# A decoder layer on one core: the 4-bit weight quantisation moved from a stage of its own into self-attention

**Profiler page.** How to read it: one execution, slowest core, us unless ns; L and a number is a source line. 1 busy time by engine, 2 the same in 40 slices (tenths; PEclk the granted TensorE clock), 3 DMA queues, 4 the chain that set the end, 5 groups by cost and what they waited for, 6 DMA issues and landing times. The chain is left out here.

```text
span 1757.0 us, 34305 instructions
## 1 busy us (share of the span) xinstructions
PE 1538.9 (88%) x13780; PEld 929.9 (53%) x13780; DVE 1326.9 (76%) x1962; ACT 822.6 (47%) x1350; POOL 196.1 (11%) x157
## 2 busy tenths in 40 slices
PE   5878999999999999999999778999996348999376
PEld 3555665666665666666666333454442245566133
DVE  4787878768776878787787428788876996576996
ACT  3556455555555454555464217666662463221211
POOL 0000000000000000000000004322223691121000
PEclk9999999999999999999999888999997568999698
DMA  5110202002101102020010020000004440000000
GB/s 165 33 40 15 76 28 70 21 26 77 36 20 63 41 15 76 27 76 15 22 56 2 1 69 10 9 9 9 6 6 164 138 134 23 0 0 1 6 19 24
DMA packets 77086, 71.54 MB, mean 41 GB/s; under 512 B 13633, under 2 KB 59457, under 8 KB 76945
## 3 DMA queue, kind: packets, MB, share of 16 engines
q1 hardware_dynamic: 72960, 55.28, 10.1%
q0 software_dynamic: 3840, 14.10, 2.6%
q10 hardware_dynamic: 144, 0.16, 0.0%
HBM read 61.80 MB, written 7.73 MB: 40 GB/s over the span
## 5 line engine op out<-in xcount | busy, mean ns | idle before, releaser
L561 PE MATMUL OB<-o,aT 128*128 128x512 f16 x1536 | 340.7, 382 | 8.4 <-DVE o L389 8.4
L561 PEld LDWEIGHTS OB<-o,aT 128*128 128x128 f16 x1536 | 151.2, 99 | 193.5 <-issue 14.8
L561 PE MATMUL PJ<-w,XT 128*128 128x128 f16 x3072 | 184.7, 221 | 6.0 <-ACT lk_swap L277 6.0
L561 PEld LDWEIGHTS PJ<-w,XT 128*128 128x128 f16 x3072 | 179.5, 99 | 15.4 <-ACT lk_swap L277 8.5
L561 PE MATMUL PJ<-XT,w 128*128 128x512 f16 x768 | 174.0, 383 | 7.1 <-issue 4.8
L277 ACT ACTIVATE lv<-PJ 128x512 f16<-128x512 f32 x64 | 38.1, 596 | 279.1 <-PE PJ L561 279.1
L934 POOL TENSOR_TENSOR x_CS<-x_ctx,x_CS 64x512 f16<-64x512 f32 x16 | 19.2, 1203 | 1049.1 <-ACT x_CS L822 1047.9
L561 PEld LDWEIGHTS PJ<-XT,w 128*128 128x128 f16 x768 | 73.2, 99 | 94.1 <-issue 11.8
L495 DVE TENSOR_TENSOR s_sb<-S,const 128x512 f32<-128x512 f32 x64 | 41.2, 685 | 73.5 <-PE S L673 73.5
L1949 PE MATMUL f_YB<-wd_ffn,f_hT 128*128 128x512 f16 (+1 forms) x264 | 68.9, 427 | 22.2 <-DVE f_hT L1839 22.2
L928 POOL TENSOR_TENSOR x_qs<-x_qs,x_qsum 128x1024 f32<-128x1024 f32 x32 | 60.9, 1904 | 186.0 <-DVE x_qsum L1007 186.0
(11 more groups left out here) (235 smaller groups left out, 3061.1 us busy)
## 6 DMA issues: line engine op xcount, KB each, us to landing
w_raw<-w_q SPq DMA_DIRECT2D x32, 256.0 KB, 2.7
w_raw<-w_lv SPq DMA_DIRECT2D x32, 256.0 KB, 3.5
o_raw<-w_o SPq DMA_DIRECT2D x8, 1024.0 KB, 5.8
o_raw<-w_lo SPq DMA_DIRECT2D x8, 1024.0 KB, 8.2
scratch<-p_rows SPq DMA_DIRECT2D x20, 256.0 KB, 2.0
X<-x SPq DMA_DIRECT2D x8, 256.0 KB, 6.1
kv_raw<-w_k SPq DMA_DIRECT2D x8, 256.0 KB, 4.1
kv_raw<-w_v SPq DMA_DIRECT2D x8, 256.0 KB, 5.1
```

The source lines that it names most:

```text
L561: last = nc.tensor.matmul(out, lhs(a), rhs(b), start=(n == 0), stop=(n == 3 * len(pairs) - 1))
```

**Starting point.**

| | before |
|---|---|
| median of three executions | 1753.72 us (1751.91 to 1754.03) |
| the profiled execution, its own time | 1759.06 us |
| its span in the profile | 1757.0 us |
| mean granted TensorE clock | 0.937 of full |
| busy: TensorE, VectorE, ScalarE, GpSimd | 1538.9, 1326.9, 822.6, 196.1 us |

**Computes.**

```python
# x: (16, 64, 512) f32; 32 query heads, 8 key heads of 128; hidden width I = 1376; ri_* = index vectors
x = x + attn(layernorm(x), w_q, w_k, w_v, w_o, w_lq, w_lk, w_lv, w_lo)   # causal, and latent keys and values
x = x + cross_attn(layernorm(x), ctx, ctx, Wq, Wk, Wv, Wo, bo, g)
x = x + ffn(layernorm(x), w_gate, w_up, w_down, ri_in, ri_mid)

def int4_block_qdq(w):                      # blocks of 16 along the last axis
    s = max(max(abs(wb), axis=-1) / 7.0, 1e-08)
    return round(clip(wb / s, -8.0, 7.0)) * s
def quant_w(w, reorder_index, select_num):
    wr = w[:, reorder_index]                # then the last 128 columns a second time
    return int4_block_qdq(concatenate([wr[:, :n], wr[:, n:], wr[:, n:]], axis=1))
Wg, Wu, Wd = quant_w(w_gate, ri_in, 128), quant_w(w_up, ri_in, 128), quant_w(w_down, ri_mid, 128)
gate, up = A @ Wg.T * g, A @ Wu.T * g       # A, g = fp8 quantised activations
h = silu(gate) * up
y = Am @ Wd.T * gm                          # Am, gm = fp8 quantised h
```

**Patch.** All 34 units are quantised during self-attention, two at a time (a pair; 17 pairs, one in every second head and the last behind the last head). For a pair GpSimd gathers the rows from DRAM straight into a buffer of the pair (eight gathers of 128 rows of 128 numbers, six for the two narrow pairs of w_down; the host hands the weights over in column blocks), TensorE transposes at the end of an even head into the two PSUM banks that the probabilities use, VectorE finds the scales and reciprocals at the start of the odd head, and ScalarE copies the pair out of PSUM ahead of its exponential, so that the banks are free. GpSimd now makes both products and the low halves, ScalarE adds and subtracts the rounding number in two passes, and GpSimd stores to DRAM and starts the gathers of the next pair only then. The loops over the head groups are unrolled. The gathers by `ri_mid` move into cross-attention, two behind each batch's normalisation on GpSimd. The weight stage keeps the transposes back, with eight PSUM banks where there were four, and loads w_down's halves from DRAM.

```diff
+PAIRS = [Pair(p) for p in range(Pair.COUNT)]      # 11 of w_gate/w_up rows, 6 of w_down; d.tiles: 4 (or 3) row tiles
...
+        @block.gpsimd                              # attention_phase
...
+            def gather(p):
+                d = PAIRS[p]
+                if p >= 1:
+                    pool.wait_ge(u_lo, p)
+                for u in range(2):
+                    for k, i in enumerate(d.tiles):
...
+                        pool.indirect_dma_start(out=out, out_offset=None, in_=table[:, :],
+                                                in_offset=bass.IndirectOffsetOnAxis(ap=idx, axis=0)).then_inc(u_in, 16)
+            def store(p):
...
+                pool.wait_ge(u_lo, p + 1)
...
+            gather(0)
+            for p, d in enumerate(PAIRS):
+                pool.wait_ge(rec_ready, p + 1)
+                pool.wait_ge(u_copied, p + 1)
+                for u in d.parts:
+                    ins = nc.gpsimd.tensor_tensor(d.columns(unit_w, u), d.columns(unit_w, u), d.spread(u_rec, u), ALU.mult)
+                ins.then_inc(u_ratio, 1)
+                pool.wait_ge(u_whole, p + 1)
+                for u in d.parts:
+                    ins = nc.gpsimd.tensor_tensor(d.columns(unit_w, u), d.columns(unit_w, u), d.spread(u_scale, u), ALU.mult)
+                ins.then_inc(u_quant, 1)
+                pool.wait_ge(u_hi, p + 1)
+                nc.gpsimd.tensor_tensor(unit16[0:d.n, :, 1, 0:d.w], unit_w[0:d.n, :, 0:d.w], unit16[0:d.n, :, 0, 0:d.w],
+                                        ALU.subtract).then_inc(u_lo, 1)
+                store(p)
+                if p + 1 < len(PAIRS):
+                    gather(p + 1)
...
         @block.scalar                              # body, head n
...
+                    if n % 2:
+                        unit_copy(n // 2)          # PSUM to unit_w, 128 x 1024
                     act.wait_ge(shifted, n + 1)
                     nc.scalar.activation(s_sb[:, :, :], s_sb[:, :, :], ACT.Exp, scale=SCALE).then_inc(exp_done, 1)
...
                         take(base, k + 5, lv[:, (h + 1) % 2, 0, 4:8, :], 1 / WS)
+                    if n % 2:
+                        unit_round(n // 2)         # two passes over unit_w
                     for j in range(4):
                         act.wait_ge(b_full, n * 4 + j + 1)
                         hi_of(head_slots(0, j // 2, g, a, j % 2), pairs(AB[j]), 1 / PS).then_inc(a_hi, 1)
...
+                    if n % 2:
+                        unit_high(n // 2)
+            for it in range(ITERS):
+                body(it, it == ITERS - 1)
+            unit_copy(HEADS // 2)
+            unit_round(HEADS // 2)
+            unit_high(HEADS // 2)
...
         @block.vector
+                    if n % 2:
+                        unit_scales(n // 2)        # largest of each block, scale, reciprocal; ahead of the scores
...
         @block.tensor
                     pe.wait_ge(p_ready, n + 1)
+                    if n % 2:
+                        pe.wait_ge(u_copied, n // 2 + 1)
...
+                    if n % 2 == 0 or n == HEADS - 1:
+                        unit_transposes((n + 1) // 2)   # behind the products with the values; waits for u_in
...
         @block.gpsimd                              # cross_phase
+            for n in range(3, BATCH):
+                norm(n, n % 2, 0)
+                norm(n, n % 2, 1)
+                gather_rows(pool, range(2 * (n - 3), min(2 * (n - 2), 2 * FT)))
...
         # weight_phase
+        BACK = [(m, i) for m in range(2) for i in range(FT)] + [(2, i) for i in range(FT)]
...
+                if b >= NB:                        # NB = 8
+                    pe.wait_ge(b_dve if b % 2 else b_act, (b - NB) // 2 + 1)
...
-            for j in range(NQ):
-                n, w, dst = shape_of(j)
-                act.wait_ge(a_read, j + 1)
-                r = ratio[0:n, j % RING, 0:w]
-
-                nc.scalar.activation(r, r, ACT.Copy, scale=WS, bias=ROUND).then_inc(rounded, 1)
-                if j >= 1:
-                    high(j - 1)
```

More of the change, by code:

```diff
@@ L21 @@
 HALF = 512
+FF = 1376
+FT = -(-FF // P)
+QB16 = 16
+TINY = 1e-8
+ROUND = 1.5 * 2.0 ** 23
 ALU = mybir.AluOpType
@@ L100, in layernorm_stats, with rows_of, blocks, spread @@
     return layernorm_finish(chain, nc, st, mv, rs)
-def attention_phase(nc, X, const, const_in, x_loaded, x_in, w_q, w_k, w_v, w_o, w_lq, w_lk, w_lv, w_lo, sem):
+def rows_of(i):
+    return min(P, FF - i * P)
+def blocks(ap):
+    return ap.rearrange("p (b e) -> p b e", e=QB16)
+def spread(scales, parts, n):
+    return scales.unsqueeze(2).to_broadcast([parts, n, QB16])
+class Pair:
+    ROWS = FT
+    COUNT = FT + 6
+    def __init__(self, p):
+        self.down = p >= FT
+        if self.down:
+            self.c, self.o = (p - FT) // 2, 2 * ((p - FT) % 2)
+            self.tiles = range(4 * self.c, min(4 * self.c + 4, FT))
+            self.n, self.w = P, min(DM, FF - DM * self.c)
+        else:
+            self.i, self.tiles = p, range(KT)
+            self.n, self.w = rows_of(p), DM
+        self.loads = 2 * len(self.tiles)
+        self.parts = [slice(0, 2)] if self.w == DM else [slice(0, 1), slice(1, 2)]
+    def columns(self, buf, u):
+        return buf[0:self.n, u, 0:self.w].rearrange("p u (b e) -> p (u b) e", e=QB16)
+    def per_block(self, buf, u):
+        return buf[0:self.n, u, 0:self.w // QB16].rearrange("p u b -> p (u b)")
+    def spread(self, buf, u):
+        per = self.per_block(buf, u)
+        return per.unsqueeze(2).to_broadcast([self.n, (u.stop - u.start) * self.w // QB16, QB16])
+PAIRS = [Pair(p) for p in range(Pair.COUNT)]
+def attention_phase(nc, X, const, const_in, x_loaded, x_in, w_q, w_k, w_v, w_o, w_lq, w_lk, w_lv, w_lo,
+                    idx_in, idx_mid, ri_in_cols, ri_mid_cols, ri_mid_last, wT_blocks, wdT_blocks, scratch, scratch_d,
+                    u_stored, sem):
     with ExitStack() as ctx:
@@ L178, in attention_phase @@
         S_flat = S[:, :, :].rearrange("p a b -> p (a b)")
-        TB = [ps(f"TB{i}", [P, 4, P]) for i in range(2)]
+        TBS = ps("TB", [P, 2, 4, P])
+        TB = [TBS[:, i] for i in range(2)]
+        TBW = TBS[:, :, :, :].rearrange("p u k n -> p u (k n)")
         OB = [ps(f"OB{i}", [P, HALF]) for i in range(2)]
@@ L203, in attention_phase @@
         p_low, value_low = sem("p_low"), sem("value_low")
+        idx_loaded, u_in, u_full, u_copied = sem("idx_loaded"), sem("u_in"), sem("u_full"), sem("u_copied")
+        u_max, u_scaled, rec_ready, u_ratio = sem("u_max"), sem("u_scaled"), sem("u_rec_ready"), sem("u_ratio")
+        u_round, u_whole, u_quant, u_hi, u_lo = (sem(n) for n in ("u_round", "u_whole", "u_quant", "u_hi", "u_lo"))
         def pj_base(h):
@@ L272, in _ @@
             body(ITERS - 1, False, True)
+        @block.gpsimd
+        def _(pool):
+            pool.dma_start(idx_in[:, :], ri_in_cols).then_inc(idx_loaded, 16)
+            pool.dma_start(idx_mid[:, 0:FT - 1], ri_mid_cols).then_inc(idx_loaded, 16)
+            pool.dma_start(idx_mid[0:rows_of(FT - 1), FT - 1:FT], ri_mid_last).then_inc(idx_loaded, 16)
+            pool.wait_ge(idx_loaded, 48)
+            def gather(p):
[4 more added lines that the diff above has]
+                    for k, i in enumerate(d.tiles):
+                        if d.down:
+                            n = rows_of(i)
+                            out, idx, table = unit_in[0:n, u, k, :], idx_mid[0:n, i:i + 1], wdT_blocks[d.o + u]
+                        else:
+                            out, idx, table = unit_in[:, u, k, 0:d.n], idx_in[:, i:i + 1], wT_blocks[u][d.i]
+                        pool.indirect_dma_start(out=out, out_offset=None, in_=table[:, :],
+                                                in_offset=bass.IndirectOffsetOnAxis(ap=idx, axis=0)).then_inc(u_in, 16)
+            def store(p):
+                d = PAIRS[p]
+                pool.wait_ge(u_lo, p + 1)
+                for u in range(2):
+                    if d.down:
+                        r = slice((d.o + u) * P, (d.o + u + 1) * P)
+                        pool.dma_start(scratch_d[r, :, DM * d.c:DM * d.c + d.w], unit16[:, u, :, 0:d.w]).then_inc(u_stored, 16)
+                    else:
+                        r = slice(d.i * P, d.i * P + d.n)
+                        pool.dma_start(scratch[u][r, :], unit16[0:d.n, u].rearrange("p a k -> p (a k)")).then_inc(u_stored, 16)
+            gather(0)
[15 more added lines that the diff above has]
+                    gather(p + 1)
@@ L277, in hi_of, with unit_copy, unit_round, unit_high @@
                 return nc.scalar.activation(dst, src, ACT.Copy, scale=scale)
+            def unit_copy(p):
+                d = PAIRS[p]
+                act.wait_ge(u_max, p + 1)
+                hi_of(unit_w[0:d.n, :, 0:d.w], TBW[0:d.n, :, 0:d.w], 1.0).then_inc(u_copied, 1)
+            def unit_round(p):
+                d = PAIRS[p]
+                w = unit_w[0:d.n, :, 0:d.w]
+                act.wait_ge(u_ratio, p + 1)
```

(115 more changed lines are left out.)

170 lines of the change are left out of this document (22 added, 148 removed).

**Outcome.** Faster: a run takes 2.3% less time than it did.

The changed kernel takes 1713.55 us (median of four executions, 1712.2 to 1714.98) against 1753.88 us before (1751.91 to 1756.74): a ratio of 0.9765, 95% interval 0.9753 to 0.9777. The forecast was 1709 us, between 1688 and 1742.

A forecast was written before the change was run, and what follows sets the result against it. Self-attention was taken as bound by TensorE (busy 592.70 of 600 us), the old weight stage as a chain of VectorE, ScalarE and GpSimd. The sum was 1754 - 83 + 18 + 5 + 15 = 1709 us, between 1688 and 1742.

The forecast's parts named there:

- What goes: Old weight stage of about 109 us: replaced by a new stage given 26 us, so 83 us are saved.
- The new stage: Weight stage after: 33 transposes back, one eviction each (17 on ScalarE, 17 us), with entry, root and exit 26 us.
- The transposes: Self-attention: 132 f32 transposes on TensorE, the bound engine, at 0.14 us each add 18 us.
- ScalarE's 4 us in every second head: Steady self-attention: about 4 us more ScalarE work in every second head is held by the slack, at no cost.
- the 5 us that were set aside for the first heads: First four heads of self-attention: no output tiles to hide the added VectorE and ScalarE work under, 5 us added.
- The last pair: End of self-attention: TensorE waits about 20 us for the last gathers, before 7.8; 12 us added, plus 3 for clock.
- The 3 us for the clock: After the wait behind the last head: 3 us added for TensorE's clock.
- The strongest way to end slower: Self-attention: every pair's gathers miss their head, TensorE stalls 5 to 6 us for each of 17, about 1800 us; slower 0.09.

**Why the total came out near and its terms did not.**

The kernel became 40 us faster (1753.9 to 1713.6 us) because the weight stage lost its quantisation: 109.6 us, in which VectorE was busy 99, became 20.0, and of the 89.6 us self-attention took back more than half. Without the quantisation anywhere, the changed kernel took 1661.1 us, so that its pairs cost 52 us inside self-attention. The forecast was 1709 us, and it came that near because errors cancelled.

**What goes, 83 us forecast.** The trace shows 89.6. The new stage was put at 26 us (17 of evictions on ScalarE, 9 around them) and takes 20: TensorE (16.4 us busy), ScalarE (16.2) and VectorE (15.5) overlap nearly whole, and beside ScalarE's 16 some 4 us are left, not 9. The stage now has eight PSUM banks for the transposes back where it had four; no run tells what that alone is worth. The forecast also read TensorE in the old stage as busy 6 to 7.5 us in ten, which holds for the two edges it had rows of; over the whole stage it was 52.9 of 109.6 us. No term hung on it.

**The transposes, 18 us forecast.** They were priced by how long all 132 take, 1.1 us for a pair's eight. Put alone into the changed kernel without its quantisation they cost 11.7 us: in the steady heads a pair adds 0.9, among the first heads, where TensorE waits for the softmax anyway, 0.2, and behind the last head nothing. The step was right in kind (TensorE is the bound there), 6 us too large.

**That ScalarE's 4 us in every second head fit into the slack: this step failed, and is the largest miss.** It was argued from ScalarE's 318 busy us of 600. A pair asks four passes of ScalarE: a copy out of PSUM, two for the rounding, one for the high half. Put alone into the changed kernel without its quantisation (1661.1 us), with no other engine working for the pairs, they made it 1686.8 us: they cost 25.7 us, against the 5 us that were set aside for the first heads. The slack is there on average, and not at every fourth head. There ScalarE also splits the output weights (3.7 us), and TensorE, with its two projection banks full, waits for ScalarE's evictions of the queries already without the passes, for 0.6 us each time but the first. With the two roundings ahead and the high half behind the splits, the first of these evictions starts 9.1 us after the products with the values, where it started 6.4 us after them, and TensorE waits 2.2 and then up to 1.0 us. It happens at seven of the 31 steps from one head to the next; most of the others are unchanged, and two of the first three grow by 0.9 us. In the changed kernel the same seven steps hold 24.7 of the 41.8 us by which all 31 are longer than without quantisation. That another order in ScalarE's program, the queries' evictions ahead of the high half, would take the wait away is likely from this, but no run tried it.

The other side of this is a run of the changed kernel with the two rounding passes cut to one column: 1721.6 us, 8 us slower than with them whole. The cut took TensorE's wait for ScalarE down from 15.1 to 3.4 us in the steady stretch, and brought GpSimd's product under VectorE's addition, so that TensorE waited for VectorE.

**The last pair, 15 us forecast (12 for the wait, 3 for the clock behind it).** TensorE waits 20.2 us behind the last head for the last pair's gathers, as forecast, where it waited 7.8 us before. The 3 us for the clock did not come: the closing tiles begin at a granted clock of 0.50 before (995.5 to 1000 us) as well as after (1040 to 1046 us), and took 45.3 and 44.0 us. With that pair's transposes moved behind the fourth closing tile the kernel took 1703.3 us, 10.3 less. Right in place and kind, and 5 us too large by that run.

**Not in the forecast at all: the loops.** The change also unrolls three loops over groups of eight heads. The kernel before with nothing but that took 1748.2 us, 6.7 less than before. Its trace shows two places. Where TensorE's loop jumps back, TensorE stands for 4.8 us with "issue", in a stretch that has no other wait over 0.6, and the step from one head to the next is 6.4 us longer; seven packets fetch code from 524 to 530 us there, and one in the same stretch of the unrolled kernel. A taken branch that costs an instruction fetch is what the Trainium skill has in "Runtime: NRT & Kernel Launch", section "Instruction fetch mechanics" ("Branching breaks sequential prefetch"); the trace agrees with that at the jump back, though no run here separates the fetch from whatever else a jump does. The other place, 3.0 us at head 8, is not a jump of TensorE: ScalarE, whose loop jumps back there, loads its activation table for 1.28 us just ahead of the evictions of the queries, and TensorE waits for them 1.0 and 1.0 us. It is the same spot in ScalarE's queue at which the pairs later cost most, and the kernel before had shown there that a little over 1 us more of ScalarE costs 3.

**GpSimd in time.** The strongest way to end slower was that the gathers of every pair miss their head. They did not: behind the last head is TensorE's only wait for them. Nor did GpSimd slow VectorE much in the changed kernel: 5.1 us of VectorE's instructions in all. The other way round it shows at one place on the path: the low half ahead of the last pair's gathers took GpSimd 3.35 us beside VectorE's splits, and the same instruction for the last pair, with VectorE idle beside it, 1.52.

The terms together, from the runs: 1754.9 for the kernel before, less 6.7 for the loops, less 87.1 for the quantisation and its stage (1748.2 to 1661.1), plus 11.7, 25.7 and 10.3 is 1708.8 us, and 5 us of the measured 1713.6 stay without a name. Against the forecast, ScalarE cost 20.7 us more (25.7 for 5), and the unnamed 5 us come on top; the transposes (6.3) and the last pair (4.7) cost less, the stage gave 4.1 more, and the loops gave 6.7. Some 26 us one way met some 22 the other, and that they nearly met was luck.

**What to carry to other kernels.**

Work that is put onto an engine with room is to be priced at its place in the queue and not by the engine's busy share: look for the points where that engine's next instruction frees a bank or a buffer that the bound engine waits for, and for the one iteration in four that carries more than the others. When work moves from a stage of its own into a loop, look at the last iteration by itself, as its prefetch has nothing to hide behind. And a run that shortens one engine's work also moves the others against each other: to tell a cause, put the suspected work back alone into a kernel without the rest.

**What the runs showed of the hardware.**

GpSimd and VectorE slowed each other, and only at certain instructions. VectorE's addition of two 128 x 1024 f32 operands in SBUF took 1.22 us alone and 2.84 us beside GpSimd's product; one split of the output weights, also with two operands in SBUF, took 2.29 us alone and up to 4.21. GpSimd's low half of 128 x 1024 took 2.12 us beside VectorE's evictions from PSUM, 2.94 where one VectorE instruction of 1.22 us with two operands in SBUF ran at the same time, and 3.69 beside the splits. VectorE's evictions from PSUM and its reductions kept their times (0.68 and 1.22 us) in both kernels and in the one with the short roundings. This is what the Trainium skill states in "SBUF — State Buffer", section "Who interferes with whom": a VectorE instruction with two SBUF inputs contends with a GpSimd instruction that reads SBUF, and one with at most one, outside the modes that use both ports, does not. The traces agree.

Leaving work out can make a kernel slower: two passes of 1.05 us cut to 0.2 us each cost 8.1 us in all, by the order in which two engines then met.

A loop can cost more than its jump: in the kernel before, ScalarE loaded its activation table (1.28 us) in each pass of its loop, three times in self-attention, and with the loops unrolled once.
